# Moving the operands of TensorE's matmuls in SBUF by small gaps

**Trace summary.** One profiled execution on the slowest core, in us unless ns is written; L12 is line 12 of the kernel. 1 busy time (PEld: TensorE's weight loads), 2 busy tenths in 40 slices (PEclk: granted clock), 3 DMA queues, 4 the chain that ended last, 5 costly groups with the idle time before them and its releaser, 6 DMA issues. The chain is left out here.

```text
span 1941.8 us, 50744 instructions
## 1 busy us (share of the span) xinstructions
PE 1926.9 (99%) x19372; PEld 1720.8 (89%) x19372; DVE 1213.3 (62%) x2113; ACT 1007.1 (52%) x1132; POOL 4.3 (0%) x16
## 2 busy tenths in 40 slices
PE   9999999999999999999999999999999999999999
PEld 7889888899888899888898888999888898857998
DVE  7576766767667676766767667676676766336322
ACT  5455454555545555454454545555454554534764
POOL 0000000000000000000000000000000000000000
PEclk9999999999999999999999999999999999999999
DMA  6656555665555656555565555655556564454774
GB/s 201 170 147 165 143 147 155 155 167 140 147 160 147 165 143 159 148 149 157 150 166 140 147 157 153 167 140 153 154 147 162 145 163 104 103 209 167 275 276 161
DMA packets 127963, 310.92 MB, mean 160 GB/s; under 512 B 33808, under 2 KB 33808, under 8 KB 108944
## 3 DMA queue, kind: packets, MB, share of 16 engines
q1 hardware_dynamic: 95808, 214.88, 42.5%
q10 hardware_dynamic: 32112, 95.43, 15.9%
HBM read 153.95 MB, written 0.52 MB: 80 GB/s over the span
## 5 line engine op out<-in xcount | busy, mean ns | idle before, releaser
L357 ACT ACTIVATE probs<-sc 128x1024 f32<-128x1024 f32 x784 | 761.1, 1024 | 734.7 <-PE sc L732 728.1
L696 PE MATMUL kp<-x_combos,weights_r 128*128 128x256 f32 x4032 | 513.8, 277 | 0.0
L696 PEld LDWEIGHTS kp<-x_combos,weights_r 128*128 128x128 f32 x4032 | 485.4, 188 | 0.0
L732 PE MATMUL sc<-rows_r,k_stack_r 96*128 96x256 f32 x3136 | 446.3, 283 | 1.5 <-ACT probs L357 0.8
L717 PE MATMUL vp<-more_weights,x_combos 128*128 128x256 f32 x3456 | 441.6, 277 | 0.0
L732 PEld LDWEIGHTS sc<-rows_r,k_stack_r 96*128 96x128 f32 x3136 | 396.8, 188 | 44.2 <-issue 40.3
L717 PEld LDWEIGHTS vp<-more_weights,x_combos 128*128 128x128 f32 x3456 | 415.9, 188 | 0.0
L749 PE MATMUL acc<-probs,v 128*32 128x256 f32 x6272 | 360.0, 381 | 0.0
L552 DVE TENSOR_TENSOR parts<-parts,kp 128x512 f32<-128x512 f32 x240 | 164.6, 686 | 277.5 <-PE kp L696 277.5
L749 PEld LDWEIGHTS acc<-probs,v 128*32 128x32 f32 x6272 | 193.2, 110 | 130.6 <-ACT probs L357 0.5
L487 DVE TENSOR_TENSOR x_combos<-ctx_raw,x_combos 128x512 fp32r<-128x512 f32 x235 | 162.7, 692 | 8.0
(11 more groups left out here) (163 smaller groups left out, 991.0 us busy)
## 6 DMA issues: line engine op xcount, KB each, us to landing
k_stack_r<-k_rows_hi SPq DMA_DIRECT2D x784, 64.0 KB, 2.3
k_stack_r<-k_rows_lo SPq DMA_DIRECT2D x784, 64.0 KB, 2.0
k_stack_r<-k_stack_r SPq DMA_DIRECT2D x196, 256.0 KB, 3.0
ctx_raw<-ctxT_dram ACTq DMA_DIRECT2D x47, 1024.0 KB, 5.9
piece<-w_all_dram ACTq DMA_DIRECT2D x176, 256.0 KB, 5.2
w_raw<-w_all_dram SPq DMA_DIRECT2D x44, 1024.0 KB, 4.8
weights<-wqk_dram SPq DMA_DIRECT2D x2, 1024.0 KB, 10.3
probs<-wkT_dram SPq DMA_DIRECT2D x1, 1024.0 KB, 5.7
```

The costliest lines, as they stand in the source:

```text
L357: nc.scalar.activation(probs[:, t % 2, g, :], sc[g % 2][:], ACT.Sigmoid).then_inc(probs_ready, 1)
L696: last = nc.tensor.matmul(k2[:, r, :], wk[i - 1][:, k, a, r * P:(r + 1) * P], xc[:, i - 1, k, b, :], start=i in FRESH and n == 0, stop=n = ...
L732: last = nc.tensor.matmul(sc[g % 2][:, j * L:(j + 1) * L], kst[0:3 * D, t // 2, g // 2, j, g % 2, t % 2 * P:(t % 2 + 1) * P], qst[0:3 * D, ...
```

**Timings so far.**

| | before |
|---|---|
| median of 3 runs | 1943.73 us |
| profiled execution, own time | 1943.46 us |
| its span in the profile | 1941.8 us |
| TensorE matmul busy | 1926.9 us (99%) |
| TensorE weight load busy | 1720.8 us (89%) |
| VectorE busy | 1213.3 us (62%) |
| ScalarE busy | 1007.1 us (52%) |
| granted TensorE clock, mean | 1.00 |
| DMA, mean | 160 GB/s |

**Task.**

```python
def _L0_xattn_ref(query, key, value, Wq, Wk, Wv, Wo):
    q = (query @ Wq.T).reshape(B, L, H, D) * scale
    k = (key @ Wk.T).reshape(B, -1, H, D)
    v = (value @ Wv.T).reshape(B, -1, H, D)
    scores = jax.nn.sigmoid(jnp.einsum('blhd,bshd->bhls', q, k))
    o = jnp.einsum('bhls,bshd->blhd', scores, v).reshape(B, L, E)
    return o @ Wo.T
...
    h = jax.nn.silu(_tlin(x, w1_w, w1_s)) * _tlin(x, w2_w, w2_s)
    h = jax.nn.gelu(_tlin(h, h1_w, h1_s), approximate=False)
    h = jax.nn.gelu(_tlin(h, h2_w, h2_s), approximate=False)
    return _tlin(h, w3_w, w3_s)
...
x = x + _L0_xattn_ref(_layernorm(x), ctx_1024, ctx_1024, Wq, Wk, Wv, Wo)   # L=256, S=25088, E=512, H=16, D=32
x = x + _L0_attn_ref(_layernorm(x), ...)
x = x + _L0_ffn_ref(_layernorm(x), ...)                                    # 512 -> 2048 -> 2048 -> 2048 -> 512
```

**Modification.** One gap grows from 16 to 80 floats per partition, the seventh value weight unit moves from the shared tile weights into more_weights, the gap before k_stack goes, the one before h_lo1 shrinks from 32 to 16 floats, and the one before the MLP's w_hi grows from 8 to 88. The piece tile of the scan is no longer allocated; its two halves lie where the eighth unit of weights was.

```diff
--- before.py
+++ after.py
@@ -122,15 +122,13 @@
 
             sb(name, [P, floats])
 
-        gap("before_more_weights", 16)
-        more_w = sb("more_weights", [P, 6, 2, 2, HE], F32R)
-        w_of = [first_w[:, i] for i in range(8)] + [more_w[:, i] for i in range(6)]
-        wk, wv_c = w_of[:7], w_of[7:]
+        gap("before_more_weights", 80)
+        more_w = sb("more_weights", [P, 7, 2, 2, HE], F32R)
+        wk, wv_c = [first_w[:, i] for i in range(7)], [more_w[:, i] for i in range(7)]
         gap("before_x_combos", 48)
         xc = sb("x_combos", [P, 7, 2, 2, HS], F32R)
         raw, tmp = sb("ctx_raw", [P, KE, CH]), sb("x_sum", [P, 2, HS])
 
-        gap("before_k_stack", 32)
         kst, kst_f32 = keep["two_types"](stack, "k_stack", [P, 2, 2, HG, 2, HS])
         parts_r, parts = keep["two_types"](stack, "parts", [P, 4, 2, HS])
         kc, vt = parts[:, 0:3], parts[:, 3]
@@ -140,7 +138,7 @@
         stats, mv = sb("ln_stats", [P, LT, 6]), sb("ln_mv", [P, LT, 4])
         zeros = keep["zeros"]
 
-        piece, bias, bits = sb("piece", [P, 2, PIECE], I32), sb("bv_rows", [P, E]), keep["bits"]
+        piece, bias, bits = next_weights[:, 3, 2:4, :].bitcast(I32), sb("bv_rows", [P, E]), keep["bits"]
 
         oT, wo_sb = v[:, 0, 0:2, :].rearrange("p a n -> p (a n)").rearrange("p (g l) -> p g l", g=G), raw
 
@@ -1202,7 +1200,7 @@
         lent = [keep["weights"][0][:, 2 * i:2 * i + 2, :, :].rearrange("p a k n -> p (a k n)") for i in range(2)]
         h_hi0, h_lo0 = (w.rearrange("p (k l) -> p k l", k=KH) for w in lent)
         h_hi = [h_hi0, keep["rows"][0][:, :, :, :].rearrange("p j g l -> p (j g) l")]
-        sb("before_h_lo1", [P, 32])
+        sb("before_h_lo1", [P, 16])
         h_lo = [h_lo0, sb("h_lo1", [P, KH, L], F32R)]
         hf, gate = sb("hf", [P, 2, L]), sb("gate", [P, 2, L])
         scale, s3_sb, y = keep["scales"], keep["s3"], sb("y", [P, LT, E])
@@ -1423,7 +1421,7 @@
         cross_attention(nc, x, ctxT, wqT, wkT, wvT, woT, wqk, wv, bv, wo, w_all, (wn, bqk, bn, bo), keep)
         keep |= {"any_inexact": sb("any_inexact", [1, 1], mybir.dt.int32), "inexact_ready": sem("any_inexact_ready"),
                  "x2": sb("x2", [P, LT, E]), "raw": sb("w_raw", [P, RING, UNIT]),
-                 "before_w_hi": sb("before_w_hi", [P, 8]), "w_hi": sb("w_hi", [P, RING, UNIT], F32R), "w_lo": sb("w_lo", [P, RING, UNIT], F32R),
+                 "before_w_hi": sb("before_w_hi", [P, 88]), "w_hi": sb("w_hi", [P, RING, UNIT], F32R), "w_lo": sb("w_lo", [P, RING, UNIT], F32R),
                  "scales": sb("scales", [P, 4, KH]), "s3": sb("s3_sb", [P, E]), "scales_loaded": sem("scales_ld"),
                  "x_hi": keep["rows"][0][:, 0, :, :], "x_lo": keep["rows"][0][:, 1, :, :], "x_split": sem("x_split"),
                  "raw_loaded": [sem(f"raw_loaded{q}") for q in range(RING)],
```

**After the run.** The edit hardly moved the run time (-0.33%).

| | before | after |
|---|---|---|
| median of 8 runs each | 1943.72 us (1943.04 to 1945.53) | 1938.70 us (1932.89 to 1940.19) |
| ratio | | 0.9967, 95% interval 0.9955 to 0.9979 |
| profiled execution, own time | 1943.46 us | 1939.30 us |
| its span | 1941.8 us | 1937.6 us |
| TensorE matmul busy | 1926.9 us | 1922.2 us |

By the medians the kernel got 5.0 us (0.26%) faster. The ratio 0.9967 takes in all executions, and the two short ones pull it down: by the means the gain is 6.4 us (0.33%). Six of its eight executions took 1938.5 to 1940.2 us, two took 1932.89 and 1933.12; the kernel before had no such second group (1943.0 to 1945.5). One execution further down, of the kernel with the MLP's two gaps alone, ran at a granted clock of 0.752, took 2392.9 us and is left out.

A forecast was written before the change was run, and what follows sets the result against it. The prediction took TensorE, busy 99% of the span, to bound the kernel where the change acts. Its terms 2.5 + 5.8 + 9.4 = 17.7 us led from 1943.7 to 1926 us, expected between 1910 and 1942.

The forecast's parts named there:

- TensorE bounds the kernel, and only shorter matmuls can bring anything: Where the change acts, TensorE is busy 99% of the span; no instruction goes, so any gain needs a shorter matmul.
- The value unit moved beside its six sisters: Value products: the seventh unit's matmuls, in more_weights, take 127.8 instead of 131.8 ns; 576 x 4 = 2.3 us, called 2.5.
- The MLP: Four MLP groups at 281 or 282 ns: both gaps give the fast value products' distance; 1280 x 4.5 = 5.8 us gained.
- The scores: Scores at 283 ns, distance moved by 128 bytes: 3136 x 6 = 18.8 us if all address, else none; half taken, 9.4.
- The key products: Key products, already at 277 ns: distance changed by 256 bytes becomes the fast value products' one, so 0.
- the feared cause: Key products' new distance is slow: 4032 x 5 = 20 us come back, scores gain nothing, about 1955 us; slower overall 0.09.
- Scan pieces: Scan pieces on VectorE, which is at 62%: they only change address, so 0.

The follow-up runs named there:

- run 116: Not a label of a run: in "still run 116 to 120 ns apart" it is a verb and the spacing of the first three scores behind most value products.

**Why the prediction was right and wrong.**

The forecast was 1926 us, 17.7 us less than before; the kernel took 1938.7, 5.0 us less, inside the range and on the right side, but under a third of the gain.

**The main cause of the outcome.** Distance here means the start of the stationary tile minus that of the moving one, modulo 512 bytes. A chunk has seven key and seven value products of 12 matmuls, eight pairs of scores of 8 matmuls, and two weighings of the values; all times are from the first start of a group to the start of the next one. The gain is 2.8 us from the one value weight unit that moved to the distance of its six sisters (from 64 to 192), 1.3 us from the key stacks and, in most executions, 1.1 us from the MLP: 5.2 us by the traces, 5.0 by the medians. Of the forecast 17.7 us, 12.7 did not come: the scores, put at 9.4 us, brought 1.3 after what the products behind them lost, and the MLP, put at 5.8, brought 1.1.

The key stacks' move (from 192 to 320) had won 6.7 us in the scores and given 5.4 back in the key and value products. These 1.3 us are not firm: two more profiles with the same distances of stacks and value weights leave 0.7 and 0.8 us of them, and with all that lies behind the stacks shifted they turn into a loss of 2.1 us. With the unit moved alone, 47 chunks took 1611.5 us instead of 1614.3; the full change took 1610.2, in which the scores are 6.7 us shorter than with the unit alone, the key products 3.1 and the value products 2.3 us longer. With only the stacks put back, the key and value products behind the first weighing of the values went back from 1.416 and 1.412 us to 1.365 and 1.362, the scores from 0.923 to 0.947 a pair, and the 47 chunks to 1611.5 us. With the key weights put back instead nothing moved, and with the stacks left at their new distance but all that lies behind them elsewhere, the two products stayed at 1.416 and 1.412 us.

**TensorE bounds the kernel, and only shorter matmuls can bring anything.** Right that TensorE bounds it: it stays 99% busy, and no other engine's busy time moved by more than 0.7 us. But what changes is the distance from start to start, and the duration of one matmul, by which the prediction reckoned, is a poor measure of it: in the MLP it fell by 2 ns, the distance by 0.8 ns.

**The value unit moved beside its six sisters, forecast 2.5 us.** Right in size: its product fell from 1.420 to 1.361 us, and alone the move saved 2.8 us in 47 chunks of the trace and 1.9 us in the medians, a ratio of 0.9991 (0.9981 to 1.0000), which is hardly clear of noise by itself. That its address makes it slow holds only in the rhythm in which those chunks enter it. In the first chunk, behind a key product at 118 ns, the unit took 1.371 us at its old place and 1.412 at the new one, and with it there the chunk took 0.6 us longer.

**The MLP, forecast 5.8 us.** This term was mis-sized: 1.1 us in most executions (118.6 to 117.8 ns between matmuls), about 6.8 us in some. The prediction took it that a pair with the fast products' distance runs at their pace. The distance does not settle it: at one and the same distance the MLP took 150.9 us in one profile and 145.2 in another. The kernel before, with only the two MLP gaps changed, has executions of 1942.2 to 1943.6 us and two of 1936.3 and 1938.1, while the kernel before shows none below 1943.0 in 40 executions. That the shorter times of the changed kernel are the MLP's fast rhythm is argued from the size: 5.7 us between the two groups and between the two MLP profiles. Of the executions in the shorter groups none was profiled; the profiled MLP of 145.2 us belongs to the single execution with the key stacks put back.

**The scores, forecast 9.4 us, half of 18.8.** The step that failed most. They gained 6.8 us by start times, of which 1.3 were left after what the other products lost. The 6 ns above the other products' mean were only partly address: behind most value products the first three scores still run 116 to 120 ns apart, and only then 113; behind the first weighing all but the first stay at 118. And the gain was reckoned as if a matmul's time belonged to it alone.

**The key products, forecast 0.** They lost 3.1 us, though not by their own distance, which was the feared cause and changes nothing: with it put back they take 9.625 us in each chunk instead of 9.626. The stream of matmuls has two steady rhythms, 113 and 118 ns, and a group tends to go on in the one it is handed. Before, in all chunks but the first, the scores never left the slow one, but the key product behind them left it after a single matmul (118 ns, then 113). After, the scores mostly leave it themselves; where they don't, behind the first weighing, the key product goes on at 118 through its 12 matmuls and hands it to the value product: +101 ns in each chunk, 4.7 us in all. With the stacks back at 192 the scores in front of it are as slow, and yet in 47 chunks it leaves the rhythm after one matmul, so the stacks' distance decides it and not the pace of the scores alone. How, stays open. The first key matmul behind any scores also takes 122 ns instead of 118.

**Scan pieces, forecast 0.** Nothing speaks against it: VectorE is busy 1213.1 us after 1213.3, and with the pieces and the unit moved alone every group of the 47 chunks but the unit's takes what it took. The pieces were not moved by themselves.

Two rules of the Trainium skill bear on this. Its page SBUF — State Buffer, section "Who interferes with whom", gives TensorE two independent read ports and says that it never waits on anyone. Its page TensorE: Matmul & The Clock Gate, section "Step-by-step: what each phase is for", says that "Loading the next tile's weights doesn't steal SBUF read bandwidth from the running matmul." By them a change of place alone would leave the time as it is. Here placement alone, with the same instructions, changed the spacing from 118 to 113 ns, so for these float32r matmuls the measurement decides: where the operands lie matters. Whether a read port is what makes the difference no run here shows.

**What to carry to other kernels.**

When a tensor-bound kernel has alternating groups of matmuls, compare starts, not durations: look at the spacing inside each group and at the first few matmuls behind each change of group. Placing a tile can win 4% on a group and lose it in the next one, so judge a gap by the sum over the whole repeated sequence, one gap at a time. A gain seen between two sister groups that differ in address need not carry over to a third group: here it held in 47 chunks, turned round in the first one, and came in the MLP only in some executions.

**What the runs showed of the hardware.**

Distances are stationary minus moving start, modulo 512 bytes.

- 128x128 by 128x256 float32r matmuls at a granted clock of 1.00 start 113 ns or 118 ns apart, with weight loads overlapped, and mostly hold one of the two over whole groups. In the kernel before and the changed one the pattern repeats within a few ns in 47 of the 48 chunks.
- The choice depends on where stationary and moving tiles lie (value product at 64: 118 ns though the matmuls ahead of it ran at 113; at 192: 113 ns), and on what the group before hands over (a value product at 192, entered behind slow scores as the last of the chunk: 118 ns in every run). No distance is fast by itself: in the first chunk, behind a key product at 118 ns, the value product at 64 ran at 113 to 114 ns from its third matmul on and took 1.371 us, and the one at 192 stayed at 118 and took 1.412.
- With every MLP distance the same, the MLP ran at 113.3 ns throughout in one profile and at 117.8 in another, and executions of one and the same program fall into two groups of times some 5 to 6 us apart: 2 of 8, 2 of 4, 2 of 10 and 2 of 9 executions in the shorter one. At the old distances none was, in 10 executions with the unit alone and in 8, 13 and 19 of the kernel before, and the spacing was 118.6 ns. What picks the rhythm of an execution stays open.
